# Prologue of a fused decoder layer reordered: context projections into idle banks, setup and convolutions moved, fills of head group 1 placed inside batch 0

### What is the reference?

```python
x = x + attention(layernorm(x))            # 16 heads of 32, rotary, causal
x = x + mamba(ctx, z=layernorm(x))         # in_proj, causal conv of 4 taps, silu, x_proj (16+16+16),
                                           # softplus(dt), a scan over 512 tokens of 512 channels x 16 states,
                                           # y + D*u, times silu(z)
x = x + moe(layernorm(x))                  # 16 experts, top 6, and a shared expert
```

### What was edited?

Batch -1 is left empty. In its place stands a `LEAD` list: the four transposes of the normalised rows, then q, x projection, rotation of q, dt, k, v, rotation of k of head group 0. The four context projections of batch 0 no longer use the two fill banks; they go into banks 2 to 5 (scores and decay in the steps), first of all on TensorE. VectorE does the first convolution ahead of the row statistics of x, the other three behind the refinement of the reciprocal deviation, and the constants (`diagD`, `tokf`) later. The one wait for all constants is split in three, and the loads are put in another order. The fills of head group 1 (q, rotation, k, rotation, v) move into steps 3, 4, 5, 6 and 13 of batch 0's group 0. Two loads of projection weights are issued at steps 2 and 15 of that group.

```diff
@@ fills @@
+    if own == 0:
+        names += {(0, 3): [("q", 0, 1)], (0, 4): [("rq", 0, 1)], (0, 5): [("k", 0, 1)], (0, 6): [("rk", 0, 1)],
+                  (0, 13): [("v", 0, 1)]}.get(at, [])
-    if 0 <= nxt < NB:
+    if 1 <= nxt < NB:
...
-TICKET = {name: n for n, name in enumerate(name for at in steps() for name in fills(*at))}
+LEAD = [("ln1", 0, 0), ("ln1", 0, 1), ("ln1", 0, 2), ("ln1", 0, 3), ("q", 0, 0), ("xproj", 0, 0), ("rq", 0, 0), ("dt", 0, 0),
+        ("k", 0, 0), ("v", 0, 0), ("rk", 0, 0)]
+TICKET = {name: n for n, name in enumerate(LEAD + [name for at in steps() for name in fills(*at)])}
@@ sync @@
-                for dst, src in ((cst[:, :], cst_d[:, :]), (par[:, :, :], par_d[:, :, :]), (inw[:, :, :], inw_d[:, :, :])):
-                    sp.dma_start(dst, src).then_inc(s_const, 16)
+                sp.dma_start(inw[:, :, :], inw_d[:, :, :]).then_inc(s_inw, 16)
+                sp.dma_start(ctxT[:, :, :], ctx_d[0, :, :, :]).then_inc(s_ctx, 16)
+                sp.dma_start(par[:, :, :], par_d[:, :, :]).then_inc(s_par, 16)
                 sp.dma_start(xa[:, :, :], x_d[0, :, :, :]).then_inc(s_load, 16)
-                sp.dma_start(ctxT[:, :, :], ctx_d[0, :, :, :]).then_inc(s_ctx, 16)
+                sp.dma_start(cst[:, :], cst_d[:, :]).then_inc(s_cst, 16)
...
+                    if (b, g, s) == (0, 0, 2):
+                        load_wqkv(2)
+                    if (b, g, s) == (0, 0, 15):
+                        load_wqkv(3)
@@ gpsimd @@
+                step_size(0, 0)
@@ scalar @@
+                rstd_guess(0, 0)
+                normalize(0, 0, xa, xa)
+                for k in range(NK):
+                    keep(lnT[:, k, :], "ln1", 0, k)
+                act.activation(identb[:, :], ident, ACT.Copy).then_inc(s_setup_a, 1)
+                act.activation(maskb[:, :], mask, ACT.Copy).then_inc(s_setup_a, 1)
+                inputs(0)
+                projected(0)
+                act.preload_act_table_set(PRE)
+                turned(0, 0, 0)
+                step_size(0, 0)
+                values(0, 0)
+                turned(0, 0, 1)
@@ vector @@
+                v.wait_ge(s_par, 16)
+                convolve(0, 0)
+                v.wait_ge(s_load, 16)
+                for t in range(NT):
+                    row_stats(0, xa, t)
+                moments(0)
+                v.wait_ge(s_setup_a, 1)
+                v.tensor_scalar(aneg[:, :, :], aexp[:, :, :], -1.0, None, ALU.mult).then_inc(s_setup_v, 1)
+                refine(0, 0, 0)
+                refine(0, 0, 1)
+                for e in range(1, NE):
+                    convolve(0, e)
+                v.wait_ge(s_cst, 16)
+                rope(0, 0, 0)
...
+                log_error(0, 0)
+                scaled_input(0, 0)
+                rope(0, 0, 1)
...
+                    if g == 0 and b == 0 and s in (4, 6):
+                        rope(0, 1, (s - 4) // 2)
@@ tensor @@
-                pe.wait_ge(s_const, 16 * 3)
-                pe.wait_ge(s_setup_v, 1 + NE)
...
+                pe.wait_ge(s_inw, 16)
+                pe.wait_ge(s_ctx, 16)
+                for e in range(NE):
+                    context(bank[2 + e], e).then_inc(s_lead, 1)
+                pe.wait_ge(s_cst, 16)
+                for name in LEAD:
+                    if name[0] == "xproj":
+                        pe.wait_ge(s_weights, 16 * 4)
+                    fill(name, 0)
+                    fill(name, 1)
+                pe.wait_ge(s_setup_v, 1 + NE)
```

More of the change, by code:

```diff
@@ L218, in mixer_phase @@
         DA = bank[4:6]
-        s_const = sem("s_const")
+        s_par = sem("s_par")
+        s_inw = sem("s_inw")
+        s_cst = sem("s_cst")
+        s_lead = sem("s_lead")
+        s_led = sem("s_led")
         s_weights = sem("s_weights")
@@ L324, in _ @@
                 sp.dma_start(xn_d[TOK:ROWS, :].rearrange("(t p) h -> p t h", p=P), x_d[0, :, 0:HALVES, :]).then_inc(s_init, 16)
+                drained(sp, "xproj", 0, 0)
+                sp.dma_start(bc_d[0, :, :], xdbl[DR:DR + 2 * DS, :]).then_inc(s_bcst, 16)
                 for b, g, s in steps():
@@ L335, in _ @@
                     if (g, s) == (0, 6) and 0 <= b < NB - 1:
-                        filled(sp, "ctx", b, NE - 1)
+                        if b == 0:
+                            sp.wait_ge(s_lead, NE)
+                        else:
+                            filled(sp, "ctx", b, NE - 1)
                         sp.dma_start(ctxT[:, :, :], ctx_d[b + 1, :, :, :]).then_inc(s_ctx, 16)
-                    if (g, s) == (0, 3) and 0 <= b < NB:
+                    if (g, s) == (0, 3) and 1 <= b < NB:
                         load_wqkv(b * NG + 3)
@@ L343, in _ @@
                         load_wqkv(b * NG + 5)
-                    if (g, s) == (3, 8) and b < NB - 1:
+                    if (g, s) == (3, 8) and 0 <= b < NB - 1:
                         load_wqkv(b * NG + 6)
@@ L354, in _ @@
                         sp.dma_start(xb[:, :, :], x_d[b, :, :, :]).then_inc(s_again, 16)
-                    if (g, s) == (3, 10) and b < NB - 1:
+                    if (g, s) == (3, 10) and 0 <= b < NB - 1:
                         drained(sp, "xproj", b + 1, 0)
@@ L427, in _ @@
             def _(act):
[L428 to L432, removed]
                 guesses = 0
@@ L537, in inputs, with projected @@
                     for e in range(NE):
-                        drained(act, "ctx", b, e)
+                        if b == 0:
+                            act.wait_ge(s_led, e + 1)
+                        else:
+                            drained(act, "ctx", b, e)
                         act.activation(u[:, e, :], cacc[:, e, :], ACT.Silu).then_inc(s_u, 1)
-                    act.preload_act_table_set(PRE)
-                act.preload_act_table_set(PRE)
+                    if b >= 1:
+                        act.preload_act_table_set(PRE)
+                def projected(b):
+                    filled(act, "xproj", b, 0)
+                    if b >= 1:
+                        act.wait_ge(s_bcst, 16 * b)
+                    f, s_used = held("xproj", b, 0)
+                    act.activation(xdbl[:, :], f[0:DR + 2 * DS, :], ACT.Copy).then_inc(s_used, 1)
+                act.preload_act_table_set(PRE)
+                act.wait_ge(s_par, 16)
+                act.wait_ge(s_setup_p, 5)
+                act.activation(aexp[:, :, :], par[:, :, 7:PAR], ACT.Exp).then_inc(s_setup_a, 1)
+                rstd_guess(0, 0)
[6 more added lines that the diff above has]
+                projected(0)
+                act.preload_act_table_set(PRE)
+                turned(0, 0, 0)
+                step_size(0, 0)
+                values(0, 0)
+                turned(0, 0, 1)
                 for b, g, s in steps():
@@ L545, in _ @@
                     old, nxt = b - 1, b + 1
-                    has_old, has_own, has_nxt = 0 <= old < NB, 0 <= b < NB, 0 <= nxt < NB
+                    has_old, has_own, has_nxt = 0 <= old < NB, 0 <= b < NB, 1 <= nxt < NB
                     if s == 2 and 1 <= n // STEPS <= NB * NG:
@@ L556, in _ @@
                         softmax(n)
+                    if g == 0 and b == 0:
+                        if s in (5, 7):
+                            turned(0, 1, (s - 5) // 2)
+                        if s == 14:
+                            values(0, 1)
                     if g == 0 and has_own:
@@ L562, in _ @@
                             turned(b, 2, (s - 11) // 2)
-                        if s == 15:
-                            pass
                     if g == 0 and has_old:
@@ L608, in _ @@
                         if s == 6:
[L609 to L613, removed]
+                            projected(nxt)
                         if s == 8:
@@ L622, in _ @@
             def _(v):
[L623 to L629, removed]
                 marks = 0
@@ L712, in rope @@
                     filled(v, "qk"[c], b, g)
-                    if c or g or b:
+                    if b == 0 and g == 1 and c == 0:
+                        filled(v, "rk", 0, 0)
+                    elif c or g or b:
                         filled(v, *(("rq", b, g) if c else ("rk", b, g - 1) if g else ("rk", b - 1, NG - 1)))
@@ L719, in convolve @@
                 def convolve(b, e):
-                    filled(v, "ctx", b, e)
-                    f, s_used = held("ctx", b, e)
+                    if b == 0:
+                        v.wait_ge(s_lead, e + 1)
+                        f, s_used = bank[2 + e], s_led
+                    else:
+                        filled(v, "ctx", b, e)
+                        f, s_used = held("ctx", b, e)
                     if b >= 1:
@@ L833, in place @@
                                                ALU.add).then_inc(s_slot, 1)
+                v.wait_ge(s_par, 16)
[13 more added lines that the diff above has]
+                for e in range(NE):
+                    v.tensor_scalar(diagD[:, e, :], ident, par[:, e, 6:7], None, ALU.mult).then_inc(s_setup_v, 1)
```

(19 more changed lines are left out.)

### What does the profiler show before the change?

One profiled execution on the slowest core, in us unless ns is written; L12 is line 12 of the kernel. 1 busy time (PEld: TensorE's weight loads), 2 busy tenths in 40 slices (PEclk: granted clock), 3 DMA queues, 4 the chain that ended last, 5 costly groups with the idle time before them and its releaser, 6 DMA issues. The chain is left out here.

```text
span 2140.1 us, 37477 instructions
## 1 busy us (share of the span) xinstructions
PE 1898.2 (89%) x12520; PEld 1500.4 (70%) x12521; DVE 1115.2 (52%) x1869; ACT 945.5 (44%) x2133; POOL 1251.1 (58%) x1177
## 2 busy tenths in 40 slices
PE   5897899879888998887729999999999999999998
PEld 2455555645556555564428899999999999999997
DVE  3366656787567866768333243444444444444342
ACT  2456555655466554475323232333333433433332
POOL 0577676776997669878625654444444444444443
PEclk9797899999998899887758999999999999999999
DMA  3665665755757557576124364455555555555543
GB/s 129 182 169 158 170 177 135 215 162 142 181 134 213 154 126 156 119 194 194 37 104 127 69 130 80 112 116 115 118 119 119 119 119 115 127 137 119 118 80 60
DMA packets 128798, 286.11 MB, mean 134 GB/s; under 512 B 18128, under 2 KB 18256, under 8 KB 125152
## 3 DMA queue, kind: packets, MB, share of 16 engines
q1 hardware_dynamic: 93120, 208.04, 34.8%
q0 software_dynamic: 35568, 76.70, 19.8%
HBM read 238.18 MB, written 47.84 MB: 134 GB/s over the span
## 5 line engine op out<-in xcount | busy, mean ns | idle before, releaser
L379 POOL TENSOR_TENSOR dBu<-du,bn 128x512 f32<-128x512 f32 x256 | 328.4, 1283 | 135.7 <-DVE hst L653 126.1
L386 POOL TENSOR_TENSOR hC<-hst,cn 128x512 f32<-128x512 f32 x256 | 328.0, 1281 | 34.7 <-issue 22.2
L653 DVE TENSOR_TENSOR_SCAN hst<-bank,dBu 128x512 f32<-128x512 f32 x256 | 309.0, 1212 | 69.0 <-ACT bank L451 65.4
L1483 PE MATMUL bank<-xh,w1h 128*128 128x256 f32 (+1 forms) x1728 | 276.0, 282 | 6.2 <-issue 6.2
L1431 DVE TENSOR_TENSOR a<-bank,silu 128x256 f32<-128x256 f32 (+1 forms) x216 | 91.1, 422 | 360.7 <-ACT silu L1356 356.8
L1483 PE MATMUL bank<-xl,w1h 128*128 128x256 f32 (+1 forms) x1728 | 275.9, 282 | 0.0
L1483 PE MATMUL bank<-xh,w1l 128*128 128x256 f32 (+1 forms) x1728 | 275.0, 281 | 0.0
L1298 POOL DMA_INDIRECT out<-y,gone x142 | 229.6, 1617 | 55.6 <-issue 41.2
L1483 PEld LDWEIGHTS bank<-xh,w1h 128*128 128x128 f32 (+1 forms) x1728 | 234.8, 180 | 15.0 <-issue 10.2
L1483 PEld LDWEIGHTS bank<-xh,w1l 128*128 128x128 f32 (+1 forms) x1728 | 231.9, 180 | 0.0
L1483 PEld LDWEIGHTS bank<-xl,w1h 128*128 128x128 f32 (+1 forms) x1728 | 231.4, 180 | 0.0
(11 more groups left out here) (167 smaller groups left out, 3318.6 us busy)
## 6 DMA issues: line engine op xcount, KB each, us to landing
bn<-bc_scratch SPq DMA_DIRECT2D x256, 256.0 KB, 3.9
cn<-bc_scratch SPq DMA_DIRECT2D x256, 256.0 KB, 4.6
raw<-in_w SPq DMA_DIRECT2D x18, 1408.0 KB
wqkv<-in_wqkv SPq DMA_DIRECT2D x16, 768.0 KB, 7.3
raw<-in_w SPq DMA_DIRECT2D x18, 512.0 KB
xa<-in_x SPq DMA_DIRECT2D x4, 1024.0 KB, 8.8
xb<-in_x SPq DMA_DIRECT2D x4, 1024.0 KB, 8.0
out<-xb SPq DMA_DIRECT2D x4, 1024.0 KB, 7.8
```

The costliest lines, as they stand in the source:

```text
L379: pool.tensor_tensor(dBu[:, n % RU, :], du[:, e, :], bn[:, n % BR, :], ALU.mult).then_inc(s_dBu, 1)
L386: pool.tensor_tensor(hC[:, n % RH, :], hst[:, n % RD, :], cn[:, n % BR, :], ALU.mult).then_inc(s_hC, 1)
L653: v.tensor_tensor_scan(hst[:, n % RD, :], DA[n % 2][:, :], dBu[:, n % RU, :], 0.0, ALU.mult, ALU.add).then_inc(s_scan, 1)
L1483: ins = pe.matmul(dst, wp[par][:, k, off + o:off + o + m], xp[:, k, :], start=(i == 0), stop=(i == 3 * NK - 1))
```

### What were the times without the change?

| what | us |
|---|---|
| time, median of 3 runs (2141.62 to 2148.01) | 2146.32 |
| the profiled execution, its own time | 2141.82 |
| its span | 2140.1 |
| TensorE busy in the span | 1898.2 (89%) |
| VectorE, ScalarE, GpSimd busy | 1115.2, 945.5, 1251.1 |
| row statistics of the first batch's x begin | 10.79 |
| values projection of head group 0, group 1: TensorE time of each | 3.73 |
| one rotation, two products of 1.10 and 1.02 | 2.1 |
| one convolution on VectorE: 0.81 and 2.31 | 3.1 |
| copy of the x projection (xdbl) begins | 57.30 |
| first scores of step 0 | 75.46 |

### What was predicted before the run?

The prediction took the prologue's serial chain to the first scan, with its waits, as the bound: 30 us saved less 12 us for the moved fills gives 18 us less, 2146 - 18 = 2128 us, range 2113 to 2143 us.

### Did it help?

New time over old: 0.9879, so faster.

The kernel with the change takes 2116.73 us (median of six runs, 2111.4 to 2126.53) against 2145.01 us (median of six, 2140.05 to 2148.49): 28.3 us less, ratio 0.9879 with a 95% interval of 0.9849 to 0.9908. A second set, on another occasion, gave 2120.35 us against 2142.85 us, ratio 0.9894 (0.9877 to 0.9910). So the gain is about 20 to 32 us by the first set and 19 to 26 us by the second.

What follows compares the result with a forecast made beforehand.

Steps and rivals of the forecast that it cites:

- The lead at the first scan: Prologue: with the waits taken out of its serial chain, first scan near 46 us instead of 76.67, about 30 us earlier.
- That the lead is carried to the end: Behind batch 0: nothing changes, so the 30 us saved less the 12 us cost stays in the total.
- The cost of the five fills in the steps: Steps 3 to 6 and 13: 15.3 us of moved TensorE work costs 12 us, some 5 us going into idle time.
- its clock part: Same steps: at the lower clock half a projection takes 3.61 us instead of 1.98, so some is added to the cost.
- The sum: Whole kernel: 30 - 12 = 18 us less, 2146 - 18 = 2128 us.
- The rival, an equal cost: Same steps: all fills at lower clock (about 28 us), softmax and scans delayed, 30 us cancelled; about 2150 us; within 0.3%: 0.12.

### Why was the prediction right?

**The main cause.** The prologue was a serial chain that ended in the first scan at 76.67 us; with the change the first scan comes at 45.90 us (48.53 in a second execution), and what the five moved fills cost in the 16 steps of batch 0's head group 0, where they now stand, is only 4.8 us (4.3 in the second). The rest of the gain reaches the end. With the reordered prologue alone, the fills left ahead of the first step, the first scan came 14.8 us earlier, 14.5 us of that were there in batch 3, and the kernel took 2126.8 us against 2139.7. The moved fills brought 16.0 us more at the first scan and 9.6 to 15.4 us more in the time.

**The lead at the first scan: right.** The prediction added up the new chain from the durations of the old one and put the first scan near 46 us; it came at 45.90. Its steps: q to end near 28 us (ended at 28.4), the x projection near 31 (32.0), dt near 34 (34.9), the scaled step near 41 (41.4), the rotation of k near 45 (44.7). It put the normalisation 1 us later, at 16; it started at 17.17, 1.9 us later, since the convolution ahead of it could start only when the first context projection was there, at 9.63 us. The steps behind it still ended within 1 us of their forecast; q waited for the last transposed rows alone, and the convolutions ended 1.6 us behind its start.

**That the lead is carried to the end: right.** With the prologue reordered and nothing added to the steps, 14.8 us at the first scan were 14.5 us over 800 us later. It is less clean where single executions are compared, as the clock moves a lead by some us either way: with the context projections put back into the fill banks the first scan came 7.8 us later than with the whole change, and 4.6 us of that were left in batch 3.

**The cost of the five fills in the steps: this is the term that was mis-sized, and its clock part had the wrong sign.** The prediction charged 12 us for 15.3 us of TensorE: some 5 us would go into idle time, and the low clock would add some. Measured, head group 0 (from the first scan to the copy of the scan's sums that ends it) grew by 4.8 and 4.3 us. These are the windows of that stretch (stretch, length, busy us of TensorE, its weight loads, VectorE, ScalarE, GpSimd, granted clock, DMA share, GB/s). Without these fills in it, in the kernel before and with the reordered prologue alone:

```profile
76.67:134.88 58.21, 49.36 (x268) 30.70 (x268) 34.17 (x46) 30.91 (x79) 46.50 (x38) 0.79 0.70 203
```

```profile
61.86:119.83 57.97, 48.21 (x268) 29.96 (x268) 34.18 (x46) 30.94 (x80) 44.05 (x36) 0.82 0.60 184
```

With three quarters of the fills' projection products left out (7.0 us of TensorE are left of 15.3), with the whole change in two executions, and with as many of these products added again (26.4 us):

```profile
45.70:103.81 58.11, 51.00 (x288) 31.64 (x288) 37.16 (x50) 32.40 (x82) 43.15 (x35) 0.88 0.67 208
```

```profile
45.90:108.89 62.99, 56.25 (x324) 35.41 (x324) 37.82 (x50) 32.71 (x82) 43.10 (x35) 0.95 0.60 192
```

```profile
48.53:110.99 62.46, 56.29 (x324) 35.34 (x324) 37.38 (x50) 32.73 (x83) 43.13 (x35) 0.95 0.63 194
```

```profile
48.05:120.86 72.81, 66.36 (x372) 41.89 (x372) 37.57 (x50) 32.71 (x82) 43.13 (x35) 0.95 0.54 167
```

TensorE's idle time in the group, length less busy, fell from 8.9 to 6.7 us: 2.1 us went into it and not the 5 us supposed. But its busy time grew by only 6.9 us for 15.3 us of added work: 8.4 us less than was added. That fits the low clock, which lasted about 24 us of the group before and about 7 us after: 17 us less at half speed are worth 8.5 us of busy time by estimate. 6.9 less 2.1 us is the 4.8 us measured. With the fills thinned the low clock lasted about 14 us and the group did not grow; with them doubled it stayed at about 7 us, gave nothing more back, and the 11.1 us more cost 9.8 to 10.3 us.

The prediction had read the low clock from 80 to 100 us of the kernel before (mean 0.59) and took it to stay with those steps. These windows show what became of it; first the kernel before, then the kernel after:

```profile
90.00:95.00 5.00, 3.89 (x16) 2.51 (x16) 1.88 (x3) 1.42 (x4) 3.70 (x4) 0.50 0.94 362
95.00:100.00 5.00, 4.51 (x24) 2.33 (x23) 1.45 (x2) 1.70 (x5) 4.87 (x5) 0.50 0.64 179
100.00:105.00 5.00, 5.00 (x10) 2.15 (x9) 3.15 (x4) 3.86 (x9) 4.89 (x5) 0.50 0.91 190
105.00:110.00 5.00, 5.00 (x19) 2.43 (x18) 1.02 (x2) 2.30 (x6) 2.99 (x3) 0.86 0.82 221
```

```profile
45.00:50.00 5.00, 1.68 (x11) 1.07 (x12) 3.88 (x6) 3.50 (x9) 1.48 (x2) 0.79 0.75 230
50.00:55.00 5.00, 5.00 (x17) 3.71 (x18) 2.81 (x4) 1.58 (x6) 4.11 (x4) 0.53 0.80 295
55.00:60.00 5.00, 4.67 (x23) 2.65 (x22) 1.93 (x4) 2.49 (x7) 3.74 (x4) 1.00 0.76 267
```

In the kernel before the clock rose at 106.4 us, after TensorE had worked without a pause since 96.4 us; until then it had paused again and again (2.65, 0.69 and 0.49 us at a time between 87 and 97 us). After the change the first half of the moved q stands at 52.69 us, TensorE has no pause from 49.9 us on, and the clock rose at 54.7 us; only that half of q ran at the lower clock (2.89 us for 1.98). The reordered prologue alone and the whole change differ in the place of these fills and in nothing else, and the mean granted clock in the group is 0.82 against 0.95: so the fills shortened it. This is one execution against two. In the other kernels with these fills in the group it was 0.95 (the whole change with its context projections in the fill banks) and 0.91 (the old prologue with the fills moved alone).

**The sum.** Predicted were 30 - 12 = 18 us. With the measured terms it is 30.8 - 4.8 = 26.0 us at the end of group 0 in the first execution and 28.1 - 4.3 = 23.9 us in the second. Behind that group the lead wandered between 23.5 and 29.8 us in the first and was 24.4 and 22.0 us in batch 3, and the profiled spans differ by 26.5 and 20.8 us; that it wanders with the clock of single executions fits the windows but was not isolated. The medians differ by 28.3 and 22.5 us in the two sets; of that, what is over or under 24 to 26 us lies within the spread of the runs (15 us for the kernel after) and has no cause shown. That the time came out inside the stated range owes something to the width of the range: the cost was put 7 to 8 us too high.

**The rival, an equal cost: not met.** It wanted a cost equal to the 30 us saved, with all fills at the lower clock. Only half a projection ran at it, and the cost was 4.8 and 4.3 us. The nearest to it was the old prologue with the fills moved alone: 9.4 us were won at the first scan, 6.6 of them paid in group 0, and the ratio of the times was 0.9990 (0.9970 to 1.0011).

### What carries over to other kernels?

A serial prologue can be costed by adding durations along its new chain, and what it wins at the first steady step was kept to the end where nothing was put into the steps (14.5 of 14.8 us). The price of work moved into steps is read from its engine's busy time and clock there, before and after, and not from its idle time alone: here 15.3 us of work cost 4.8 us, of which idle time took 2.1 us and a shorter low clock 8.4 us; once the low clock got no shorter, a further 11.1 us cost 9.8 to 10.3. Moving work out from ahead of the first step pays only as far as the next chain lets it: 9.4 us with the old order, where the chain from dt over the scaled step came next, and 16.0 us with the new one.

### What did the runs show of the hardware?

The granted clock differs between executions of one program, and it moves its time. Head group 1 of batch 3 is far from the change, and has the same 354 products in both of these windows (stretch, length, busy us of TensorE, weight loads, VectorE, ScalarE and GpSimd, granted clock, DMA share, GB/s), the first of the kernel before, the second of the old prologue with the fills moved alone:

```profile
884.00:947.00 63.00, 55.87 (x354) 39.30 (x354) 42.32 (x58) 35.45 (x94) 45.52 (x37) 0.81 0.69 173
```

```profile
887.50:944.00 56.50, 50.84 (x354) 35.97 (x354) 38.11 (x56) 35.89 (x95) 45.87 (x38) 0.91 0.66 194
```

The window is 6.5 us shorter at a clock of 0.91 than at 0.81 (7.0 us between the copies that bound the group). A difference of that size between two single profiles need not be an effect of a change.

Low clock behind an idle stretch can last differently long in two executions of one kernel. In the second execution of the whole change TensorE stood idle for 5.60 us between the context projections and the transposes, and then worked at 1.2 GHz for the transposes and most of q (0.50 and 0.51 in the last two of these windows); q took 6.18 us:

```profile
15.00:20.00 5.00, 0.00 (x0) 0.00 (x0) 4.20 (x15) 3.21 (x6) 0.00 (x0) 0.97 0.73 292
20.00:25.00 5.00, 3.90 (x17) 3.19 (x18) 4.82 (x8) 2.87 (x7) 0.00 (x0) 0.50 0.00 0
25.00:30.00 5.00, 5.00 (x7) 2.00 (x8) 1.43 (x2) 3.60 (x6) 0.00 (x0) 0.51 0.00 0
```

The Trainium skill, page "TensorE: Matmul & The Clock Gate", Part 1 ("What's actually happening"), says that "the default state is throttled, and activity releases the throttle"; the trace agrees with it here. In the first execution TensorE was idle for 5.11 us at the same place, the low clock was over at 24.0 us, ahead of q, and q took 3.67 us.

The clock column needs care at the start of a program. The kernel before shows 1.00 from 0 to 60 us, yet its first transposes, the first work of TensorE, took 3.74 us for 16, the same as the 3.75 us after the change in windows at 0.60. Only from 24.59 us on are its weight loads 0.43 us apart instead of 0.85. A 1.00 in the first windows of a program, here up to 24.5 us, is not a measured clock.
